# Last layer by feature rows: tiles of 8 batches instead of 4, and output in batch order

### What does this kernel compute?

```python
x = x + L0(x, cond)      # mixture of experts: 2 of 8 per batch, inner 512, and one shared MLP
x = x + L1(x, cond)      # x W + b, and an adapter weighted by the conditions
x = x + L2(x, cond)      # a 128x128 matrix made for each batch
expert = argmax(cond, axis=-1)                      # L3
up     = einsum('bsd,bhd->bsh', x, W_up[expert])   + b_up[expert][:, None, :]     # inner 256
gate   = einsum('bsd,bhd->bsh', x, W_gate[expert]) + b_gate[expert][:, None, :]
hidden = silu(up) * gate
x = x + einsum('bsh,bdh->bsd', hidden, W_down[expert]) + b_down[expert][:, None, :]
```

### Which lines change?

Layer 3 works with features on the partitions throughout. A tile holds 8 batches (256 tokens), so there are 23 tiles. The split weights and the biases of all experts lie in one buffer `w3`; a tile's expert (6,168 bytes in each of 128 partitions, 771 KB) is copied by one transfer from there to one of six buffers `wq`. The layer 3 weights are loaded and split during the tiles of layer 0, by ScalarE and VectorE. While layers 1 and 2 run, ScalarE copies each finished batch into its slot of `x3s` (VectorE takes the last eight). GpSimd adds each tile's result to its batches in the residual. At the end TensorE transposes the residual, ScalarE and VectorE take it out of PSUM, and eight stores write the output in batch order. The tables of rows, the bias rows, their clearing, and the identity products are gone.

The core of the diff:

```diff
-TB3, TB3_SHIFT = 4, 2
+TB3, TB3_SHIFT = 8, 3          # T3 = 23 tiles instead of 38
+ROW3 = 2 * W3 + B3 // P
+BUFS3 = 6
...
+            sp.wait_ge(m_add, finished(T0 - 1))
             sp.wait_ge(f_down, finished(V - 1))
-            for e in range(E):
-                sp.dma_start(w3_raw(e), w3_d[e]).then_inc(ld_w3[e], 16)
...
-            def store(t, k, rows):
-                sp.wait_ge(e_out, finished(t))
-                for q in range(TB3):
-                    sp.dma_start(out_d[bass.ds(rows[q], 1)].rearrange("b s f -> (b s) f"),
-                                 osb[q * S:(q + 1) * S, k, :]).then_inc(stored[k], 16)
+            sp.dma_start(x3s[:, 0:B, :], xt_d).then_inc(x3_fill, 16)
+            sp.dma_start(x3s[:, B:, :], xt_d[:, 0:SL3 - B, :]).then_inc(x3_fill, 16)
...
+            for t in range(T3):
+                if t >= BUFS3:
+                    sp.wait_ge(e_out, finished(t - BUFS3))
+                sp.dma_start(wq[:, t % BUFS3, :].bitcast(F32),
+                             w3[:, bass.ds(expert_of3[t], 1), :].rearrange("p a n -> p (a n)").bitcast(F32)).then_inc(ld_q[t % BUFS3], 16)
+            for n in range(NG):
...
+                rows = out_d[n * G:(n + 1) * G].rearrange("b s f -> (b s f)").rearrange("(p w) -> p w", p=P)
+                sp.dma_start(rows, osb[:, n, :]).then_inc(stored, 16)
...
+            def add3(t, par):                                   # GpSimd
...
+                for q in range(TB3):
+                    row = res[:, bass.ds(rows[q], 1), :].rearrange("p a s -> p (a s)")
+                    last = pool.tensor_tensor(row, row, zs3[:, par, q, :], ALU.add)
+                last.then_inc(e_add, 1)
...
+            def place(n):                                       # ScalarE, for group n of layer 2
+                slots = slots_of(n)
+                act.wait_ge(q_x3, n + 1)
...
+                for j in range(G // 2 if n == NG - 1 else G):
+                    last = act.copy(x3s[:, bass.ds(slots[j], 1), :].rearrange("p a s -> p (a s)"), res[:, n * G + j, :])
+                last.then_inc(placed, 1)
...
                 gen_even(GEN_STEP.get(g, ()))
-                for e in W3_STEP.get(g, ()):
-                    if e < E - 2:
-                        w3_hi_part(e)
+                if g >= 3:
+                    place(g - 3)
...
+            def tile3(t, j, result=True, more=True):            # ScalarE
+                silu(t, j % 2, j % BUFS3)                       # two of 128x256
+                hi3(t, j % 2)                                   # 128x512, waits for both products of VectorE
+                if more:
+                    act.wait_ge(e_in, 2 * t + 2)
+                    x3_hi_part(t + 3, j % 3)                    # 128x256
+                if result:
+                    result3(t - 2, j % 2, (j - 2) % BUFS3)      # 128x256
...
+            def tile3(t, j, more=True):                         # VectorE
+                mul3(t, j % 2, j % BUFS3)                       # two of 128x256
+                lo3(t, j % 2)                                   # 128x512
+                if more:
+                    x3_lo_part(t + 3, j % 3)                    # 128x256
...
+            def inner3(t, j):                                   # TensorE: 12 passes of 256 columns
...
+                for c in range(2):
+                    for what in range(2):
+                        a = what * I3 + c * P
+                        last = split_product(ps[:, 2 * (j % 2) + c, what * NT3:(what + 1) * NT3],
+                                             [part3(j % BUFS3, k, a) for k in range(2)], [xs3[:, j % 3, k, :] for k in range(2)])
+                    last.then_inc(e_in, 1)
+            def down3(t, j):                                    # 6 passes of 256 columns
...
+            for n in range(NG):
+                tokens = res[:, n * G:(n + 1) * G, :].rearrange("p b s -> p (b s)").rearrange("p (r w) -> p w r", w=4)
+                for w in range(4):
+                    last = pe.transpose(bank(n)[:, w * P:(w + 1) * P], tokens[:, w, :], ident)
+                last.then_inc(y_turn, 1)
```

More of the change, by code:

```diff
@@ L47 @@
 N0, SL3 = T0 * TB, T3 * TB3
-NT = TB * S
-N3 = B + SL3
+NT, NT3 = TB * S, TB3 * S
+N3 = B
 G = 16
@@ new lines, in build @@
+        w3 = at("w3_hi_lo", A, [P, E, ROW3], F32R)
+        RL = A + E * ROW3 * 4
+        w2raw = at("w2_raw", RL, [P, E, F])
+        w2p = at("w2_parts", RL + 4096, [P, 3, E, F], BF16)
+        mask = at("mask", RL + 10240, [P, F])
+        w1raw = at("w1_raw", RL + 10752, [P, 3 * F])
+        er_raw = at("cond_er_raw", RL + 12288, [P, B])
+        yraw = at("cond_t_raw", RL + 12800, [P, B])
+        yp = at("cond_t_parts", RL + 13312, [P, 3, B], BF16)
+        ysum = at("cond_t_sum", RL + 14080, [P, B])
@@ L203, in build @@
+        x3s = at("x3_slots", RW, [P, SL3, S])
+        wq = at("tile_weights3", RX, [P, BUFS3, ROW3], F32R)
+        RH = RX + 36992
+        st = at("silu_out", RH, [P, 2, 2, NT3])
+        h3h = at("hidden3_hi", RH + 4096, [P, 2, 2, NT3], F32R)
+        h3l = at("hidden3_lo", RH + 8192, [P, 2, 2, NT3], F32R)
+        xs3 = at("tile_x3", RH + 12288, [P, 3, 2, NT3], F32R)
+        zs3 = at("tile_out3", RH + 18432, [P, 2, TB3, S])
+        osb = at("out_rows", RS, [P, NG, 512])
         kc = sb("constants", [P, C_END])
@@ L379, in _ @@
                 bring_expert(t)
[L380 to L385, removed]
+                if 7 <= t < 10:
+                    split_out(t - 7)
+                if 4 <= t < 4 + E:
+                    sp.dma_start(w3_raw(t - 4), w3_d[t - 4]).then_inc(ld_w3[t - 4], 16)
+                if 11 <= t < 17:
+                    n = t - 11
@@ L386, in _ @@
                     stack_in(n // 3, 3 - n % 3)
-            for done, count in ((b3_rows, 32), (er_done, 1), (w1_lo, 1)):
+            for done, count in ((er_done, 1), (w1_lo, 1)):
                 sp.wait_ge(done, count)
-            sp.wait_ge(m_xs, T0)
+            sp.wait_ge(m_add, finished(T0 - 1))
             sp.wait_ge(f_down, finished(V - 1))
-            for e in range(E):
-                sp.dma_start(w3_raw(e), w3_d[e]).then_inc(ld_w3[e], 16)
-            rows = b3_split.rearrange("k p n -> k (p n)")
@@ L396, in _ @@
[L396 to L405, removed]
@@ L418, in _ @@
[L418 to L423, removed]
+            sp.dma_start(x3s[:, 0:B, :], xt_d).then_inc(x3_fill, 16)
+            sp.dma_start(x3s[:, B:, :], xt_d[:, 0:SL3 - B, :]).then_inc(x3_fill, 16)
+            _, expert_of3 = nc.values_load_multi_w_load_instructions(
+                expert3[0:1, 0:T3], engines=SP, min_val=0, max_val=E - 1,
+                skip_runtime_bounds_check_because="the table holds experts")
@@ L505, in _ @@
-                if g in W3_LO_ODD:
-                    w3_lo_part(W3_LO_ODD[g])
-            def bring3(t, k, rows):
-                for q in range(TB3):
-                    last = pool.tensor_copy(x3t[:, k, q * S:(q + 1) * S], res[:, bass.ds(rows[q], 1), :].rearrange("p a s -> p (a s)"))
-                last.then_inc(e_x, 1)
-            def slot_batches3(t, tiles):
-                _, rows = nc.values_load_multi_w_load_instructions(
-                    batch3[0:1, bass.ds(TB3 * t, TB3 * tiles)], engines=POOL, min_val=0, max_val=B + TB3 - 1,
-                    skip_runtime_bounds_check_because="the table holds batches and empty ones")
-                return [rows[k * TB3:(k + 1) * TB3] for k in range(tiles)]
@@ L521, in _ @@
-            pool.wait_ge(q_x3, NG)
[L522 to L527, removed]
-                    pool.wait_ge(e_xlo, 4 * i + k + 1)
-                    bring3(4 * i + k + 4, k, rows[k])
-            rest = T3 - T3 % 4
-            rows = slot_batches3(rest, T3 % 4)
-            for k in range(T3 % 4):
-                pool.wait_ge(e_xlo, rest + k - 3)
-                bring3(rest + k, k, rows[k])
+            pool.wait_ge(batches3, 1)
@@ new lines, in _ @@
+            pool.wait_ge(q_x3, NG)
+            pool.wait_ge(placed, NG)
+            pool.wait_ge(last_placed, 1)
+            def add3(t, par):
+                _, rows = nc.values_load_multi_w_load_instructions(
+                    batch3[0:1, bass.ds(TB3 * t, TB3)], engines=POOL, min_val=0, max_val=BP - 1,
+                    skip_runtime_bounds_check_because="the table holds batches and empty ones")
+                pool.wait_ge(e_out, finished(t))
+                pool.wait_ge(e_add, t + CREDIT)
+                for q in range(TB3):
+                    row = res[:, bass.ds(rows[q], 1), :].rearrange("p a s -> p (a s)")
+                    last = pool.tensor_tensor(row, row, zs3[:, par, q, :], ALU.add)
+                last.then_inc(e_add, 1)
@@ L537, in _ @@
+            with pool.Fori(0, T3 // 2) as i:
+                for par in range(2):
+                    add3(2 * i + par, par)
+            if T3 % 2:
+                add3(T3 - 1, 0)
         @block.scalar
@@ L600, in _, with w3_hi_part @@
                         expert_hi(half // 2, half % 2)
```

(183 more changed lines are left out.)

277 lines of the change are left out of this document (79 added, 198 removed).

### What does the profiler show before the change?

The page is one execution under the profiler, slowest core; times in us unless marked ns, Lnnn a source line. Parts: engine busy times, 40 slices in busy tenths (PEclk is TensorE's granted clock), DMA queues, the critical chain, the costliest instruction groups (busy, mean ns, idle before and its releaser), DMA issues.

```text
span 455.3 us, 10199 instructions
## 1 busy us (share of the span) xinstructions
PE 388.2 (85%) x2284; PEld 330.0 (72%) x2285; DVE 299.8 (66%) x629; ACT 217.2 (48%) x510; POOL 235.3 (52%) x892
## 2 busy tenths in 40 slices
PE   2978869949989999999999999989983989988860
PEld 2656547729867889989999999956762878877750
DVE  3788787654777777767776777785967455554530
ACT  5755546623344455555555555585430344543430
POOL 1644534531647577677777777557894332222100
PEclk9989999987999999999999999998999799999995
DMA  7728787465464687989766676161000011111111
GB/s 271 314 51 289 282 241 313 203 253 237 155 230 172 207 279 266 239 293 311 259 228 233 247 275 226 53 217 63 1 4 2 8 27 27 27 27 25 26 27 28
DMA packets 20692, 75.54 MB, mean 166 GB/s; under 512 B 7516, under 2 KB 12892, under 8 KB 15966
## 3 DMA queue, kind: packets, MB, share of 16 engines
q1 hardware_dynamic: 20672, 75.31, 48.0%
HBM read 59.39 MB, written 15.90 MB: 165 GB/s over the span
## 4 chain that ended last, share of the span: by engine, by line
DVE 30%; PE 20%; ACT 15%; issue 13%; SPq 11%; POOL 4%; DMA 4%; DVEq 1%; POOLq 0%; ACTq 0%
PE ps L1143 16%; DVE ps L881 10%; SPq L410 9%; ACT hidden_hi L586 7%; DVE ps L866 4%; ACT hidden_hi L567 3%; DVE hidden_lo L870 3%; DVE hidden_lo L885 3%; ACT gelu_out L581 2%; DMA expert_weights<-expert_weights_split 2%; ACT w_bot L625 1%; SPq L402 1%; POOL x_lo L494 1%; DMA b<-in_b_layer 1%; PE ps L1365 1%
## 5 line engine op out<-in xcount | busy, mean ns | idle before, releaser
L1143 PE MATMUL ps<-tile_x,expert_weights 128*128 128x384 f32 x672 | 146.3, 346 | 12.1 <-issue 7.1
L1143 PEld LDWEIGHTS ps<-tile_x,expert_weights 128*128 128x128 f32 x672 | 116.3, 190 | 26.0 <-DVE hidden_lo L885 14.4
L465 POOL TENSOR_TENSOR residual<-residual,tile_out 128x32 f32 x336 | 73.6, 258 | 56.2 <-DVE tile_out L891 56.2
L586 ACT CAST hidden_hi<-ps 128x384 fp32r<-128x384 f32 x112 | 53.8, 481 | 94.8 <-DVE ps L881 89.9
L885 DVE TENSOR_TENSOR hidden_lo<-ps,hidden_hi 128x384 fp32r<-128x384 f32 x112 | 62.4, 558 | 49.4 <-ACT hidden_hi L586 47.0
L1143 PE MATMUL ps<-hidden_hi,expert_weights 128*128 128x384 f32 x224 | 75.6, 338 | 1.0 <-DVE hidden_lo L885 1.0
L1143 PE MATMUL ps<-x_hi_lo,shared_weights 128*128 (+1 forms) x192 | 58.0, 430 | 20.2 <-DVE hidden_lo L870 12.0
L455 POOL CAST tile_x<-x_hi_lo 128x64 fp32r x336 | 63.3, 242 | 21.5 <-issue 21.4
L881 DVE TENSOR_TENSOR ps<-gelu_out,ps 128x384 f32<-128x384 f32 x112 | 62.5, 558 | 9.2 <-PE ps L1143 6.9
L1143 PEld LDWEIGHTS ps<-x_hi_lo,shared_weights 128*128 128x128 f32 x192 | 37.2, 201 | 34.6 <-DVE hidden_lo L870 18.7
L581 ACT ACTIVATE gelu_out<-ps 128x384 f32<-128x384 f32 x112 | 55.7, 497 | 6.1 <-PE ps L1143 6.1
(11 more groups left out here) (165 smaller groups left out, 614.5 us busy)
## 6 DMA issues: line engine op xcount, KB each, us to landing
expert_weights<-expert_weights_split SPq DMA_DIRECT2D x28, 1536.0 KB, 6.7
expert_weights_split<-expert_weights SPq DMA_DIRECT2D x8, 1536.0 KB, 8.7
weight_stage<-in_w_layer SPq DMA_DIRECT2D x8, 768.0 KB, 5.7
w_hi_lo<-in_w_layer SPq DMA_DIRECT2D x8, 384.0 KB, 6.0
out<-tile_out SPq DMA_DIRECT2D x152, 16.0 KB, 1.4
x_raw<-in_x_feature SPq DMA_DIRECT2D x4, 512.0 KB, 6.1
layer_weight_parts<-w_parts SPq DMA_DIRECT2D x3, 256.0 KB, 7.4
w_stack<-layer_weight_parts SPq DMA_DIRECT2D x2, 384.0 KB
```

The costliest lines, as they stand in the source:

```text
L465: last = pool.tensor_tensor(row, row, zs[:, par, q, :], ALU.add)
L586: act.copy(hh[:, c, 0:NT], bank(2 * c + 1, NT)).then_inc(f_hi, 1)
L1143: last = pe.matmul(out, w[a], m[b], start=start and n == 0, stop=stop and n == 2)
```

### How long did it take before?

| | |
|---|---|
| median of 3 runs | 455.97 us (455.94 to 457.34) |
| the profiled execution's own time | 457.12 us |
| its span | 455.3 us |
| TensorE, share busy | 85% |
| VectorE / ScalarE / GpSimd | 66% / 48% / 52% |
| mean granted TensorE clock | 0.961 |

### What was predicted before the run?

The prediction took the sync engine's store queue to bound layer 3 of the kernel before. Layer 3 25 us less, placing 6 more, weight splitting 1 more: 456 - 25 + 6 + 1 = 438 us, between 425 and 452 us.

### Did it help?

Run time went down by 4.0%.

The changed kernel takes 438.33 us (median, 437.77 to 438.96) against 456.65 us of the kernel before on the same chip; the ratio is 0.9599, with a 95% interval of 0.9575 to 0.9624. The forecast was 438 us.

A forecast was written before the change was run, and what follows sets the result against it.

The forecast's parts named there:

- The stores bind the loop, at 2.47 us a tile: Layer 3 of the kernel before: the sync engine's queue of stores sets the pace, 2.47 us a tile.
- Layer 3, 80 us and 25 us less: Changed layer 3: tiles 62 us, start and drain 7, transposes and stores 11; 80 us, 25 less than before.
- ScalarE sets the pace: New layer 3 loop: ScalarE's operations, its idle time during VectorE's second product and hand-overs make about 2.7 us a tile.
- The transfers overlap: Layer 3 weights, 771 KB a tile: 3.4 us if transfers never overlapped, but expected to overlap with six buffers.
- The feared way to the other side: Layer 3 transfers within SBUF at half the assumed rate, 6.7 us a tile; kernel ends near 500 us; slower: chance 0.08.
- Splitting the layer 3 weights inside layer 0: Layer 0, where TensorE is nearly always busy: splitting the weights there costs perhaps 1 us.
- Placing, "about 6 us later": Layers 1 and 2: ScalarE's 120 copies, 0.22 us each, hold up the adapter's conversions; layer 3 starts about 6 us later.
- Tile width: Layer 3: TensorE's 18 passes of 256 columns, at two thirds of 1.22/6 us each, stay under 2.45 us a tile.

### Why was the prediction right in its total, and where two terms missed?

**The main cause.** In layer 3 the kernel before issued four output stores for each of 38 tiles, 152 in all at 0.51 us each, and loaded their rows from a table. The queue needed 2.47 us a tile, the engines 2.16. Four result buffers hid this for half of the loop; from the 20th tile on the results waited for stores, and 9.4 us of stores were left behind the last result. With one store for each tile in place of four, no table of rows, so that the output is in slot order, and nothing else changed, that kernel took 441.6 us, 14 us less (ratio 0.969), and its layer 3 fell from 103.3 to 87.6 us. The whole change brings layer 3 to 76.8 us. The other 11 us come with the new loop: 23 tiles at 2.58 us, 59 us, where 38 went at 2.09 us, 79 us, less what the transposes and stores at the end cost anew. The Trainium skill, "DMA: Bandwidth & Descriptors", section "Issuing engines are not separate DMA queues", calls the sequencer's time to start a DMA "usually small relative to the DMA itself"; for stores of 16 KB that landed 1.4 us after issue it was not small here, at 0.51 us each, and it set the pace of the loop's second half.

**The stores bind the loop, at 2.47 us a tile: right, but not from its start.** That pace was read from the end of the loop. The first 19 tiles went at 2.16 us, and 7 of the 15.7 us that one store for each tile took off layer 3 lie behind the last result: from it to the end of the span it was 9.4 us, and 2.3 us with one store for each tile.

**Layer 3, 80 us and 25 us less: right.** Measured 76.8 us from its first product, 26.5 us less than the 103.3 of before (put at 105). Of the parts, the tiles were put at 2.7 us and took 2.58; the transposes and output, put at 11 us, took 9.8 (427.24 to 437.0). TensorE was to stay under 2.45 us a tile; at 0.125 us a pass its 18 passes take 2.25.

**ScalarE sets the pace: half right.** Its sum of 2.7 us for a tile was near the measured 2.58, but it left out that VectorE's own round, with its wait for ScalarE, is as long. Without ScalarE's conversion of the input a tile took 2.47 us, 0.11 us less, about a third of what was taken off; when VectorE was spared its subtraction too it fell to 2.28 us. An engine's idle time in a sum (the wait for the product) is a sign that a second engine may be tied with it.

**The transfers overlap: right.** At 3.6 us from issue to landing for 771 KB, one each 2.58 us, TensorE waited for them 0.6 us in all of layer 3. The feared way to the other side, 6.7 us a tile, did not come.

**Splitting the layer 3 weights inside layer 0, "perhaps 1 us": the step that failed.** The stage up to layers 1 and 2 grew by 6.1 us. The prediction looked at TensorE's busy share and took the work for filler. But VectorE does four products, four subtractions and a result in a tile, and the two subtractions of 0.6 us for the weights sit ahead of the next product: eight tiles took 7.29 us instead of about 6.4. Without these subtractions the stage was 4.2 us shorter, while the waits for expert weights rose from 1.7 to 3.3 us. The rest of the loss, beside the loads of the layer 3 weights and ScalarE's conversions, was not isolated.

**Placing, "about 6 us later": the price missed, and so did the mechanism.** It was to hold up the adapter's conversions. It did not: they follow each other after 3.6 to 3.9 us with the copies between them, and after 3.3 to 3.8 us ahead of the first copies. Layers 1 and 2 became 4.1 us shorter; the weight splitting and the clearing had left them, which is the likely reason, not tested alone. A copy of 32 columns cost 0.125 us and not 0.22. What placing costs lies behind the last result: 9.5 us to the first product of layer 3 instead of 3.4. Part of that are gaps of up to 3.2 us between groups while weight transfers are in flight; with four of the first six transfers held back the kernel took 434.6 us, some 3 us less (ratio 0.954 against 0.960). The net of both is +2.1 us, where +6 was forecast.

**The total.** 25 less, 6 more and 1 more gave 18 less; measured were 26.5 less, 2.1 more and 6.1 more, 18.3 less. The last two errors cancel, so the exact total owes something to luck.

**Tile width.** The prediction priced passes by their columns, two thirds of the time of 384 columns for 256. With tiles of 4 in the new layout the kernel took 518 us: passes of 128 columns took 0.213 us each at a granted clock of 0.50. Passes of 256 columns took the same 0.213 us at 0.50, in the first tiles of the changed kernel's layer 3, and 0.125 us at 1.00. At that clock a pass has one price at both widths; at 1.00 no such pass of 128 columns was run. The width of 8 batches is part of the change's gain, not a detail.

### What carries over to other kernels?

When a loop issues many small transfers to addresses from a table, count the time to issue them against the pace of the loop; restoring the order inside SBUF and storing large pieces at the end can be cheaper, and replacing the stores alone by one large one is a quick test. Before placing extra work on an engine that is "half busy", look at what it must do next in its queue: two operations of 0.6 us in front of products that a chain waits for lengthened a tile from 6.3 to 7.3 us where nothing else held it up. Prefetches that start early can slow down what still runs; start only those that are needed first.

### What did the runs show of the hardware that was not expected?

- TensorE's granted clock was 0.50 (1.2 GHz) over the whole loop of the kernel with tiles of 4, in the stretches read from 360 to 505 us, though the records show it busy all the time, with passes of 128 columns. In the changed kernel, with passes of 256 columns, it was 0.50 from 360.2 to 363.5 us and 1.00 from 364 us on. The Trainium skill, "TensorE: Matmul & The Clock Gate", section "What's actually happening", lets the gate follow how busy the array has been. Here the busy share by the records and the granted clock do not go together; since the ends of these records are modelled, their share need not be the activity of the array, and the runs do not tell the two apart.
- At a granted clock of 0.50 passes of 128 columns and of 256 columns, each with its own weight load, both start 0.213 us apart.
- Transfers within SBUF of 6,168 bytes in each partition land 3.6 us after issue, and at one each 2.28 us TensorE did not wait for them between 365 and 415 us.
- Sixteen copies of 128x32 on ScalarE take 2.0 us together, though the record of a single one lasts 0.21 us: they overlap and follow each other at 0.125 us.
- ScalarE's gaps between groups of such copies grew from between 0.4 and 0.8 us to about 3 us beside transfers that it did not wait for.
